# Weight tiles and x chunks issued as chunks are transposed, and Wr with the prefix steps

**Profile.** The page is one execution under the profiler, slowest core; times in us unless marked ns, Lnnn a source line. Parts: engine busy times, 40 slices in busy tenths (PEclk is TensorE's granted clock), DMA queues, the critical chain, the costliest instruction groups (busy, mean ns, idle before and its releaser), DMA issues.

```text
span 518.5 us, 6389 instructions; the slowest of 8 cores (512.9 to 518.5 us)
## 1 busy us (share of the span) xinstructions
PE 409.9 (79%) x1902; PEld 184.7 (36%) x1940; DVE 296.6 (57%) x482; ACT 142.5 (27%) x205; POOL 94.5 (18%) x166
## 2 busy tenths in 40 slices
PE   0000058999599999789799999999999999997934
PEld 0000023444244444233244444444444444443411
DVE  3520005755256657667687787677676767665651
ACT  4601122544244435112232232211221112101100
POOL 2730016642000000110122022101010100111310
PEclk9999999999799999898899999999999999999997
DMA  7999995995234553323534541431223133313423
GB/s 172 255 241 167 164 190 182 253 223 145 66 65 118 123 123 102 90 92 103 142 102 122 123 86 50 109 102 45 68 93 101 40 63 102 100 43 110 115 69 133
DMA packets 66386, 62.15 MB, mean 120 GB/s; under 512 B 52746, under 2 KB 52746, under 8 KB 66352
## 3 DMA queue, kind: packets, MB, share of 16 engines
q1 hardware_dynamic: 55440, 29.38, 24.1%
q0 software_dynamic: 6304, 15.58, 14.3%
q10 hardware_dynamic: 4608, 16.78, 11.6%
HBM read 47.36 MB, written 8.39 MB: 108 GB/s over the span
## 4 chain that ended last, share of the span: by engine, by line
PE 65%; DMA 9%; SPq 7%; DVE 6%; issue 5%; ACT 4%; POOL 2%; ACTq 1%; POOLq 0%; DVEq 0%
PE PS L268 47%; PE PS L379 8%; PE PS L360 8%; DMA lnT<-lnc 7%; SPq L204 6%; ACT lnc L639 2%; DMA ln2T<-lnc 1%; ACTq L614 1%; PE PS L343 1%; DVE X L531 1%; DVE STA L572 1%; ACT lnc L673 1%; DVE WF L498 1%; DMA out<-X 1%; DVE bn L536 1%
## 5 line engine op out<-in xcount | busy, mean ns | idle before, releaser
L268 PE MATMUL PS<-lnT,WK 128*128 128x512 bf16 x497 | 120.9, 387 | 79.6 <-DMA lnT<-lnc 78.9
L268 PE MATMUL PS<-lnT,WV 128*128 128x512 bf16 x506 | 119.1, 381 | 0.4
L268 PEld LDWEIGHTS PS<-lnT,WK 128*128 128x128 bf16 x512 | 49.9, 99 | 143.1 <-issue 86.7
L473 DVE SCALAR_TENSOR_TENSOR KP<-ET,cE,PS 128x1024 f32<-128x1024 f32 x16 | 20.5, 1281 | 90.9 <-PE PS L268 88.4
L268 PEld LDWEIGHTS PS<-lnT,WV 128*128 128x128 bf16 x512 | 50.4, 98 | 61.4 <-issue 1.8
L268 PE MATMUL PS<-lnT,WR 128*128 128x512 bf16 x251 | 64.4, 399 | 9.5 <-ACT TH L665 9.3
L379 PE MATMUL PS<-WF,ln2T 128*128 128x512 bf16 x251 | 59.6, 388 | 12.8 <-DMA ln2T<-lnc 12.6
L360 PE MATMUL PS<-WO,yT 128*128 128x512 bf16 x249 | 56.8, 379 | 0.4
L673 ACT ACTIVATE lnc<-X,nb,rs 128x1024 bf16<-128x1024 f32 x16 | 19.9, 1241 | 101.7 <-POOL nb L755 101.7
L639 ACT ACTIVATE lnc<-XT,nb,rs 128x1024 bf16<-128x1024 f32 x27 | 33.5, 1240 | 50.0 <-POOL nb L734 47.1
L572 DVE TENSOR_TENSOR_SCAN STA<-dec,carry,KP 128x512 f32<-128x512 f32 x32 | 41.1, 1284 | 5.9 <-DVE KP L565 5.9
(11 more groups left out here) (78 smaller groups left out, 328.4 us busy)
## 6 DMA issues: line engine op xcount, KB each, us to landing
XT<-x_own ACTq DMA_DIRECT2D x16, 512.0 KB, 4.0
XR<-x_own SPq DMA_DIRECT2D x16, 512.0 KB, 4.1
out<-X SPq DMA_DIRECT2D x16, 512.0 KB, 2.9
XT<-x_pre ACTq DMA_DIRECT2D x11, 512.0 KB, 7.6
X<-WfT POOLq DMA_DIRECT2D x8, 512.0 KB, 3.8
WK<-WkT POOLq DMA_DIRECT2D x8, 256.0 KB, 18.1
WV<-WvT POOLq DMA_DIRECT2D x8, 256.0 KB, 20.0
WR<-WrT POOLq DMA_DIRECT2D x8, 256.0 KB, 35.5
```

Source lines behind the costliest of these rows:

```text
L268: ins = e.matmul(psum, W[:, m * 1024 + kc * 128: m * 1024 + (kc + 1) * 128], lnT[:, o:o + 512], start=(kc == 0), stop=(kc == 7))
L473: e.scalar_tensor_tensor(KP[:], ET[n % 2][:], cE[:, m:m + 1], bank(2 * (n % 2), 2), ALU.min, ALU.mult).then_inc(v_uk, 1)
```

**Timings so far.**

| | before |
|---|---|
| median of 3 runs | 520.64 us (519.8 to 522.22) |
| the profiled execution's own time | 520.04 us |
| its span, slowest core | 518.5 us |
| spans of the eight cores | 512.9 to 518.5 us |
| granted TensorE clock, mean, eight cores | 0.967 to 0.976 |
| TensorE matmul busy | 409.9 us (79%) |
| VectorE busy | 296.6 us (57%) |
| share of the chain that ended last: PE, DMA, SyncE's queue | 65%, 9%, 7% |

**Computes.**

```python
x = x + attn(layernorm(x))          # x: (4, 4096, 1024) float32
x = x + ffn(layernorm(x))

def attn(x):
    r = sigmoid(einsum('btd,ed->bte', x, Wr))
    k = einsum('btd,ed->bte', x, Wk)
    v = einsum('btd,ed->bte', x, Wv)
    scale = exp(t * log(sigmoid(decay)))            # t: position in the sequence
    state = cumsum(k * v / clip(scale, 1e-10), axis=1) * scale
    return einsum('btd,ed->bte', rmsnorm(r * state, ln_w), Wo)

def ffn(h):
    return h @ W.T + b + h @ (up_aux @ (lora_up @ (lora_down @ down_aux))).T
```

**Modification.** Only four x chunks are issued at the start instead of eight; the others follow one by one, each behind a normalisation. GpSimd's queue issues tile 1 of Wk and Wv once chunk 2 has been transposed, tile 2 after chunk 3, and so on to tile 6 after chunk 7, with tile 7 right behind. Before, tile 1 was issued at once and tiles 2 to 7 when x chunk 3 had landed. The tiles of Wr, which before followed without a wait, wait for the Wk projections of prefix steps: two tiles after 2 steps, two after 3, two after 4, two after 5. The transposes stay on SyncE's DMA queue.

```diff
@@ scalar_program
             def x_load(c):
                 if 8 <= c < 11:
-                    e.wait_ge(a_ap, c - 7)
+                    e.wait_ge(a_ap, c - 5)
                 elif c >= 11:
                     e.wait_ge(a_ap, c - 2)
@@
-            for c in range(8):
+            for c in range(4):
                 x_load(c)
@@
             for c in range(8):
                 normalise(c)
-                if c < 3:
-                    x_load(8 + c)
+                if c < 7:
+                    x_load(4 + c)
@@ gpsimd_program
-            weights(WK, Wk_h, 1, d_wk)
-            weights(WV, Wv_h, 1, d_wv)
-            e.wait_ge(d_x[3], 16)
-            for m in range(2, 8):
-                weights(WK, Wk_h, m, d_wk)
-                weights(WV, Wv_h, m, d_wv)
+
+            for c in range(2, 8):
+                e.wait_ge(d_T[c % 4], 16 * (c // 4 + 1))
+                weights(WK, Wk_h, c - 1, d_wk)
+                weights(WV, Wv_h, c - 1, d_wv)
+            weights(WK, Wk_h, 7, d_wk)
+            weights(WV, Wv_h, 7, d_wv)
             for m in range(8):
+                e.wait_ge(p_k, 2 + m // 2)
                 weights(WR, Wr_h, m, d_wr)
```

**After the run.** Slower: a run takes 2.9% more time than it did.

| | before | after |
|---|---|---|
| median of 4 runs | 520.22 us (517.62 to 522.22) | 537.04 us (531.41 to 542.48) |
| median of the runs compared | 520.22 us (4) | 535.49 us (3: 531.41 to 538.58) |
| the profiled execution's own time | 520.04 us | 531.41 us |
| its span, slowest core | 518.5 us | 529.6 us |
| spans of the eight cores | 512.9 to 518.5 us | 489.1 to 529.6 us |

The change made the kernel slower: ratio 1.029, interval 1.019 to 1.039.

The account below looks back on a forecast made before the run. The prediction took the DMA engines to bound the kernel up to the first prefix step. From 520.6 us it took off 28 at the start and added 3 in the prefix steps: about 495 us, range 483 to 506.

Parts of the forecast that it names:

- 28 were forecast: At the start, up to the first prefix step: the eighth transpose lands at 53 us against 81.6, a gain of 28 us.
- The start is bound by the DMA engines: Up to the first prefix step, DMA engines bind, not compute; in 14 to 72 us weights take 70.5%, transposes 19.8%.
- A transpose costs 1.9 us, loads add theirs, and the eighth lands at 56 us at the latest: Behind 14 us: eight transposes (15 us), about five weight pairs (16 us), seven x chunks (11 us), 42 us without idling.
- The 43 us that the prediction gives: At the start: normalisations alone, 2.9 us each, would allow the eighth transpose to land at some 43 us.
- Some 3 us are given back in the prefix steps: In the prefix steps: Wr, then Wo, fall beside transposes 8 to 15, for which 3 us of loss is allowed.
- The sum, mended: Whole kernel: 520.6 us, less 28 at the start, plus 3 in the prefix steps, is about 495 us.
- The route to a slower result: In the prefix steps: Wr, Wo and x slow later transposes, two landings of some 20 us return, about 525 us; slower 0.04.
- the later work does move up with it: After the start: all later work moves up with the 28 us gain, as PE rules the rest.

**Why the prediction was wrong.**

**The cause.** A transpose by DMA goes through all 16 engines in step, and a single engine that has another load to carry brings it to that load's pace. So the change gained 8.9 us at the start, where 28 were forecast, and lost 15.9 us in TensorE's wait for chunks 12 to 15 and some 3 us in slow matmuls between. That one engine is enough was shown by test stages put ahead of the kernel: with no other load eight transposes took 11 us (1.4 us each); beside loads on one engine out of 16 they took 11 us each, and the mean of their packets rose from 21 to 244 ns. The kernel before did its loads first: transposes crawled beside them until 69 us, and then ran freely. In 69 to 74 us of its trace the queues show (packets, MB, share of 16 engines)

```profile
q1 hardware_dynamic: 4023, 1.00, 115.1%
q0 software_dynamic: 12, 0.03, 1.6%
```

that is, nearly four transposes in 5 us. The change spread the same loads among the transposes, so that nearly every transpose had some load beside it. At first these were x chunks alone, since no weight tile was let out before 34.9 us. In 15 to 35 us of the trace after the queues moved next to nothing but

```profile
q1 hardware_dynamic: 3931, 0.98, 63.5%
q10 hardware_dynamic: 605, 2.18, 51.0%
```

x chunks on q10 and transposes on q1, at 197 packets per us, and the fourth transpose landed at 40.2 us: holding the weights back is not enough while x chunks trickle in. Then the weight tiles came. In 60 to 69 us of the trace after:

```profile
DMA packets 1247, 0.52 MB, mean 58 GB/s; under 512 B 1127, under 2 KB 1127, under 8 KB 1247
...
q1 hardware_dynamic: 1112, 0.28, 120.9%
q0 software_dynamic: 135, 0.25, 24.3%
```

About four engines' worth of weight packets (24.3% of 16), one transpose in 9 us, and 58 GB/s in all: the engines count as full and do next to nothing. Beside full loads transposes are as slow, but the loads at least go through; 174 GB/s passed in 45 to 60 us of the kernel before (the line stands below). Issuing fewer loads at a time made the transposes little faster and lost the bandwidth besides.

**"The start is bound by the DMA engines": right, and read too simply.** The engines were busy, but a share of busy time is not work. The transposes' 19.8% of before was 30 ns a packet, little more than the 21 ns of a transpose alone, while a transpose took many times as long: the share left out the time for which packets waited for their turn.

**"A transpose costs 1.9 us, loads add theirs, and the eighth lands at 56 us at the latest": this is the step that failed.** It adds up each queue's engine time as if no queue waited for another. Beside a load that lasts a transpose takes about 66 turns (1,056 packets over 16 engines), and each turn lasts as long as a weight packet, 0.988 x 16 x 15 us / 1261 = 0.19 us: 12 us, however few bytes go beside it. The trace of before held that; the weight packets just priced are the first of these two queues in 45 to 60 us:

```profile
DMA packets 2523, 2.61 MB, mean 174 GB/s; under 512 B 1403, under 2 KB 1403, under 8 KB 2523
...
q0 software_dynamic: 1261, 2.29, 98.8%
q1 hardware_dynamic: 1262, 0.32, 17.3%
```

one transpose packet for one weight packet, and 1,262 packets are 1.2 transposes in 15 us. (The Trainium skill, "DMA: Bandwidth & Descriptors", section "Queues, rings and completion order", says that each DMA engine takes turns between its queues packet by packet. This trace agrees, one packet for one, if the profile's packets are the ones that are meant there.) That the engines also wait for each other in a transpose is shown by the stage with one loaded engine. The eighth was ready for TensorE at 72.9 us and not at 53. That the goal of the sum was within reach is shown: with all early loads issued at once and no new one until the eighth transpose had landed, it landed at 36.5 to 38.0 us, and the kernel took 504 to 512 us. (The 43 us that the prediction gives as what normalisation would allow does not follow from its 2.9 us for each: seven of them behind 14 us are 34.)

**"Some 3 us are given back in the prefix steps": mis-sized.** TensorE's wait for chunks 12 to 15, in prefix step 8, grew by 15.9 us on the profiled core, from 5.69 to 21.58 us. In 100 to 112 us of the trace after the queues show

```profile
q0 software_dynamic: 892, 1.37, 71.0%
q10 hardware_dynamic: 219, 0.82, 21.6%
q1 hardware_dynamic: 870, 0.22, 16.7%
```

0.8 of a transpose in 12 us, because the last Wr tiles, the small tensors and the first loads of Wo and the second layer's weights are issued in one go as the fifth Wk projection ends. With those loads held until the sixteenth transpose had landed, and nothing else altered, the kernel took 517 to 522 us, as before the change; with the Wr tiles and all behind them merely issued earlier, right behind the last Wk and Wv tiles, 528 to 531 us.

**The sum, mended.** 495 us, with 20 us more for the eighth transpose (72.9 against 53), 13 us more for the wait in step 8 (15.9 against 3), and 3 us that went into slow matmuls behind the start, gives 531 us; the profiled execution took 531.4. The other two runs compared took 535.5 and 538.6 us: the delay differs from core to core and from one execution to the next.

**The route to a slower result was named, and priced too low.** The prediction's counter-case had later transposes as slow as the first, at 525 us, with a chance of 0.04 for slower. It came about: two later landings held the chain for 25.0 and 11.2 us. The trace of before spoke for it, with 1.2 transposes in 15 us beside loads that lasted. And the counter-case still counted on the whole gain at the start, of which less than a third came.

**Where it held.** Core 4 of the profiled execution ended at 489.1 us, where it took 513.5 before: its fourth transpose landed at 24.8 us and its eighth at 42.5 us, while on the other seven these landed at 38.5 to 44.9 and 66.8 to 80.4 us. When the start is early, the later work does move up with it. Why this core escaped is not shown.

**What to carry to other kernels.**

Price a DMA transpose by its packets per microsecond in the stretch where it will run, not by its share of engine time: here 700 or more alone, and some 70 to 200 in the stretches with loads beside them. Put loads and transposes into separate stretches, loads first and in bulk; with the loads held away from most of the transposes this kernel took 483 to 489 us, against 518 to 522 before and 531 to 540 with the loads interleaved. Where a DMA share is near full and the GB/s of the same slice are low, look for one queue that holds the others.

**What the runs showed of the hardware.**

- One loaded engine of 16 holds a transpose on all of them: 1.96 MB in 85 us instead of 2.09 MB in 11 us. Whether transposes hold loads up as well stays open: in 14 to 72 us x packets took 0.305 x 16 x 58 us / 967 = 293 ns each after the change, against 0.206 x 16 x 58 / 1064 = 180 ns before, but in the stage with one loaded engine the load packets took 0.059 x 16 x 85 us / 504 = 159 ns.
- The packets of one queue can add up to more than the whole of the engines' time (141.5%), which fits packets that count as in flight while they wait for another engine. The time of one packet, 21 ns against 244 ns, tells work from waiting; the share does not.
- A halting start costs TensorE clock. The windows of after show (busy us and count of each engine, granted clock, DMA share, GB/s):

```profile
60.00:72.00 12.00, 0.53 (x3) 0.04 (x1) 0.00 (x0) 0.00 (x0) 1.07 (x2) 0.71 1.28 74
72.00:100.00 28.00, 27.12 (x113) 11.73 (x114) 16.27 (x28) 12.57 (x20) 5.31 (x10) 0.88 1.08 183
126.00:148.00 22.00, 0.42 (x3) 0.15 (x3) 0.00 (x0) 5.64 (x7) 12.10 (x8) 0.59 1.02 190
```

  After its waits of 12.35 and 21.58 us TensorE resumes at the lower of its two levels, 1.2 GHz instead of 2.4 (at 72.9 us eight matmuls took 3.57 us, at 79.2 us eight took 1.89), and 28 us at a mean of 0.88 are some 3 us of work lost. The kernel before ran at 1.00 from 80 to 120 us.
